# Where a decoder kernel loads the four matrices of its decaying average

## The diff under test

The tiles of `DecayWeights` are reserved at the beginning of the feed-forward, ahead of its first half, rather than ahead of its second, and the semaphore of their loads lives for the whole feed-forward. SyncE issues two matrices in step 8 and two in step 9 of the first half, the steps after that of the last tile, rather than one in each of the steps 2 to 5 of the second half. The small vectors and the first columns of the decaying average stay where they were.

```diff
@@ quantised_feed_forward
         eps = sb("eps", [P, FROWS])
         hid = sb("hid", [P, 2, IB, FCOLS])
         banks = ps("banks", [P, 8, 512])
+        decay.reserve()
+        decay_here = sem("decay_here")
@@ first half, SyncE, step(n)
                         if second:
                             sp.dma_start(raw_down[:], w["down"].rearrange("(b p) n -> p b n", p=P)).then_inc(down_here, 16)
+                        if isinstance(n.index, int) and n.index in (FSTEPS, FSTEPS + 1):
+                            for i in (2 * (n.index - FSTEPS), 2 * (n.index - FSTEPS) + 1):
+                                decay.load_matrix(sp, i, decay_here)
                         t = n.back(2)
@@ between the halves
-        decay.reserve()
         with ExitStack() as ctx2:
             m2 = Memory(nc, ctx2, "ffnd")
@@
-            decay_here = sem2("decay_here")
             PARTS = 2
@@ second half, SyncE, step(n)
-                        if isinstance(n.index, int) and 2 <= n.index < 6:
-                            decay.load_matrix(sp, n.index - 2, decay_here)
                         if isinstance(n.index, int) and n.index == FSTEPS:
                             decay.load_vectors(sp, decay_here)
```

## The computation

```python
def _act_fake_quant(x, clip_factor):
    scale = jax.nn.sigmoid(clip_factor) * jnp.max(jnp.abs(x)) / QMAX
    return jnp.clip(_ste_round(x / scale), -QMAX - 1.0, QMAX) * scale
...
# L0_ffn: x is (2, 2048, 512), w_gate and w_up (1408, 512), w_down (512, 1408)
h = _act_fake_quant(jax.nn.silu(gate) * up, clip_down[0])      # needs the maximum over all of h
return jnp.einsum('bsi,hi->bsh', h, _weight_fake_quant(w_down))
...
# L1_attn, the decaying average
xk = x * time_mix_k + x_prev * (1.0 - time_mix_k)              # xv and xr likewise
k = jnp.einsum('bth,oh->bto', xk, W_k)
v = jnp.einsum('bth,oh->bto', xv, W_v)
r = jax.nn.sigmoid(jnp.einsum('bth,oh->bto', xr, W_r))
wkv = _wkv_full(k, v, time_decay, time_first)
out = jnp.einsum('bth,oh->bto', r * wkv, W_o)                  # W_k, W_v, W_r, W_o are 512 x 512
```

## Baseline

| | before |
|---|---|
| median of 3 runs | 2869.26 us (2867.5 to 2869.38) |
| the profiled execution: its own time | 2872.21 us |
| the profiled execution: its span | 2870.4 us |
| TensorE matmul busy in the span | 2562.2 us (89%) |
| VectorE busy | 2227.8 us (78%) |
| ScalarE busy | 1417.2 us (49%) |
| GpSimd busy | 507.3 us (18%) |
| HBM read and written | 136.18 MB and 92.80 MB |

### Its profile

One profiled execution on the slowest core, in us unless ns is written; L12 is line 12 of the kernel. 1 busy time (PEld: TensorE's weight loads), 2 busy tenths in 40 slices (PEclk: granted clock), 3 DMA queues, 4 the chain that ended last, 5 costly groups with the idle time before them and its releaser, 6 DMA issues. The chain is left out here.

```text
span 2870.4 us, 83037 instructions
## 1 busy us (share of the span) xinstructions
PE 2562.2 (89%) x35314; PEld 1807.5 (63%) x35336; DVE 2227.8 (78%) x4028; ACT 1417.2 (49%) x2561; POOL 507.3 (18%) x661
## 2 busy tenths in 40 slices
PE   6788988988997879999999987897689999988998
PEld 5666666666675556777677754443367777765665
DVE  3898998889998528888888774977678888871886
ACT  7667657776676112323333223545356666641454
POOL 2223322332223110000000000005401111120122
PEclk9899999999998879999999999999889999998999
DMA  2000111111111221121221114529941212123332
GB/s 87 19 17 33 55 41 33 33 49 39 40 33 64 97 82 53 52 74 52 74 67 47 43 59 158 187 77 337 301 133 55 78 59 89 59 74 97 123 115 77
DMA packets 172717, 234.24 MB, mean 82 GB/s; under 512 B 17858, under 2 KB 94018, under 8 KB 171332
## 3 DMA queue, kind: packets, MB, share of 16 engines
q1 hardware_dynamic: 172356, 229.01, 24.4%
HBM read 136.18 MB, written 92.80 MB: 80 GB/s over the span
## 5 line engine op out<-in xcount | busy, mean ns | idle before, releaser
L600 PE MATMUL delta_banks<-both_columns,both_mats 128*128 128x256 f32 x1536 | 388.8, 398 | 4.4 <-ACT both_line L844 3.4
L600 PEld LDWEIGHTS delta_banks<-both_columns,both_mats 128*128 128x128 f32 x1536 | 283.1, 194 | 49.6 <-ACT both_line L844 6.3
L862 ACT ACTIVATE both_product<-both_line,delta_conv_w 128x256 f32<-128x256 f32 x576 | 248.6, 496 | 9.7 <-DVE both_conv L1071 8.7
L1475 PE MATMUL ctxatt_banks<-both_product,ctxatt_oT 128*128 128x512 f32 x512 | 228.4, 599 | 4.9 <-DVE ctxatt_norm_y L1588 4.9
L1436 PE MATMUL ctxatt_banks<-both_line,both_mats 128*128 128x256 f32 x960 | 221.4, 384 | 1.1 <-SPq L1387 1.1
L1436 PEld LDWEIGHTS ctxatt_banks<-both_line,both_mats 128*128 128x128 f32 x960 | 180.6, 193 | 24.6 <-SPq L1387 1.4
L1131 DVE TENSOR_TENSOR delta_t_sys<-delta_t_sys,delta_squares 128x30 f32<-128x30 f32 (+14 forms) x480 | 171.6, 357 | 16.5
L1128 DVE TENSOR_TENSOR delta_squares<-delta_t_sys 128x30 f32<-128x30 f32 (+14 forms) x480 | 169.9, 354 | 12.5 <-issue 0.2
L844 ACT ACTIVATE both_line<-delta_banks,delta_proj_b 128x256 f32<-128x256 f32 x192 | 88.0, 458 | 170.6 <-PE delta_banks L600 170.6
L1475 PEld LDWEIGHTS ctxatt_banks<-both_product,ctxatt_oT 128*128 128x128 f32 x512 | 95.3, 191 | 115.5 <-issue 109.0
L1522 ACT ACTIVATE ctxatt_probsT<-ctxatt_banks 128x512 f32<-128x512 f32 x128 | 69.5, 594 | 189.1 <-PE ctxatt_banks L1457 189.0
(11 more groups left out here) (358 smaller groups left out, 5820.6 us busy)
## 6 DMA issues: line engine op xcount, KB each, us to landing
h<-ffn_hid SPq DMA_DIRECT2D x66, 256.0 KB, 2.0
ffn_hid<-h SPq DMA_DIRECT2D x6, 1536.0 KB
both_columns<-xT SPq DMA_DIRECT2D x16, 512.0 KB, 4.9
delta_x<-x SPq DMA_DIRECT2D x16, 512.0 KB, 3.7
xT<-delta_newT SPq DMA_DIRECT2D x16, 512.0 KB, 3.0
x<-delta_new SPq DMA_DIRECT2D x16, 512.0 KB, 4.7
both_line<-xT SPq DMA_DIRECT2D x16, 512.0 KB, 5.9
ctxatt_x<-x SPq DMA_DIRECT2D x16, 512.0 KB, 5.1
```

Of the source, the lines that this page charges most:

```text
L600: mm = pe.matmul(b_proj[:, p % 2, 0:B * P], wT[NAMES[i]][:, k, g * P:(g + 1) * P], xT_sb[:, n.parity, k], start=k == 0, stop=k == KB - 1)
L862: made = act.activation(slot(n, i)[:, j - 1, g].rearrange("p (b t) -> p b t", b=B), line[:, i, g, :, j:j + P], ACT.Copy, scale=conv_w[:, i ...
L1475: mm = pe.matmul(b_o[:], oT[:, b, k, :], wo[:, k, :], start=k == 0, stop=k == PAIRS - 1)
```

## Expected

The second half of the feed-forward was taken as bound by its transfers. Of 10.7 to 12.2 us of transfer time for 4.2 MB, 9 us were taken off: 2869.3 - 9 = 2860 us, range 2854 to 2867 us.

## Timing with the edit

New time over old: 0.9977, so close to no change.

| | before | after |
|---|---|---|
| median of 20 runs each | 2867.99 us (2861.33 to 2874.36) | 2861.58 us (2856.65 to 2867.66) |
| ratio of after to before | | 0.9977, 95% interval 0.997 to 0.9985 |
| the profiled execution: its own time | 2872.21 us | 2865.40 us |
| the profiled execution: its span | 2870.4 us | 2863.5 us |
| HBM read and written | 136.18 and 92.80 MB | 136.18 and 92.80 MB |

The account below looks back on a forecast made before the run.

Parts of the forecast that it names:

- Bound by transfers: Second half of the feed-forward: DMA engines busy all the time at 392 and 345 GB/s, engines waiting for transfers.
- No cost at the end of the first half: Near 1900 us, DMA engines idle: four matrices need about 12 us, some 40 us are left, no cost expected.
- The size of the term: Second half of the feed-forward: taking out four matrices, about 4.2 MB, saves 10.7 to 12.2 us of transfer time.
- The discount: Second half: VectorE limits some tiles and first tiles stay in SBUF, so 9 of about 11 us come back.
- The strongest way to the other side: Second half: VectorE-ScalarE-TensorE chain paces tiles, shorter queue only idles longer; time stays about 2868 us (within 0.2%: 0.23).

Follow-up runs that it names:

- the first comparison: The kernel after the change against the kernel before it, 20 runs each: median 2861.58 us against 2867.99 us, ratio 0.9977.
- the second one: The kernel after the change run once more, unaltered, beside other variants on one chip, against the kernel before: ratio 0.997, interval 0.9954 to 0.9985.

## Review

### Why the prediction was right, and where it was off

The prediction was 2860 us, 9 us less than the 2869.3 us that it had for before, in a range of 2854 to 2867 us. Measured were 2861.58 us, 6.4 us less than the 2867.99 us of before in the longer series. It gave 0.74 to a gain of over 0.2%: the gain was 0.23%, with an interval of 0.15 to 0.30%, so this came out narrowly.

The main cause. The second half of the feed-forward is limited by its queue of transfers, and the change takes 4.2 MB out of its queue. The stretch from its first rounding to the decaying average's first matmul took 152.1 and 149.5 us in two traces of before, and 140.3 and 139.5 us in two of after: 10.9 us less in the mean. With the four matrices loaded early and then again in the second half, the stretch was 148.5 us and the kernel's time was back at 1.0003 of before. So it is the load in the second half that cost.

Bound by transfers: right. The prediction read this from a DMA share of 1.05 and 1.06 and from the engines' waits for transfers. With eight loads of 1 MB in the second half the stretch grew to 157.6 us, and the kernel to 1.0032 of before. With all four at the end of the half the tiles ran as fast as after the change (105.8 us from the first to the last matmul by the down weights, 105.7 us after), but the tail, from the last of these matmuls to the first of the decaying average, grew from 28.1 to 38.5 us, since the last stores stood behind the matrices. What counts by these runs is how much the queue must move by the end of the half, and not which tile waits for it.

What these runs don't separate is why a load in the full queue costs. Before the change, issuing the four matrices held SyncE for 10.7 us (1.45, 0.83, 3.35 and 5.08 us), about as much as the stretch gained; at the end of the first half the same four issues took 2.5 us. So an issue's length goes, in the main, with the state of the queue. But all the loads were of one size and form and issued by SyncE, so bytes, the number of transfers and SyncE's time are not told apart.

No cost at the end of the first half: right, as far as the runs show. The prediction argued from a DMA share of 0.00 and a busy TensorE from 1900 to 1925 us, and from some 12 us that four matrices need. After the change, the first is issued at 1896.65 us and all are moved by 1910 us, about 13 us later; TensorE is busy 24.89 of 25 us, and the first half's gate matmuls take 158.3 us from first to last, as before.

The size of the term: right to about 1 us. It was 10.7 to 12.2 us by the 345 and 392 GB/s of two windows, and 10.9 us were measured, 9.2 to 12.6 us by pairs of single traces. The Trainium skill, page "DMA: Bandwidth & Descriptors", section "Specifications", gives about 358 GB/s as the HBM limit of one core, half of what its HBM stack gives, which by an estimate from that figure makes 11.7 us of 4.2 MB. The traces lie on both sides of it: full windows show 331 to 392 GB/s, so it was no upper limit here. The cost was not in proportion to the bytes, either: two matrices left in the second half cost 3.8 us, and eight loads 17.7 us.

The discount: no reason for it shows, and that the total came near is in part luck. The prediction held back some 2 us because VectorE would become the limit of some tiles and because the first tiles are kept in SBUF. The stretch gave the full term, so nothing to speak of was held back there. VectorE did come near: after the change it is busy 22.71, 23.52 and 22.84 of 25 us in the three windows from 1975 to 2050 us. And by one trace the last two of the four matrices were worth less than the first two: with two of them left in the second half the stretch was 143.7 us, between about 150 us with four and 140 us with none.

Part of the stretch's gain is missing later. From the decaying average's first matmul to the first turning matmul of the last stage, 567.5 and 566.0 us passed in the two traces of before, and 568.8 and 569.1 us in those of after. From the stretch's beginning to that point the sum is 719.6 and 715.5 us before, 709.1 and 708.6 us after: 8.7 us less in the mean. Behind that point all four take 208.9 to 209.0 us. That the change itself cost these 2 us is not shown: with nothing loaded early and all four matrices at the end of the half, where nothing was gained, the same way took 568.5 us, with eight loads in the half 568.5 us, and with four early and four late 563.6 us.

The forecast of 9 us lies just above the 4.3 to 8.6 us of the first comparison, and inside the second one, which gave 0.997, about 8.6 us, with an interval of 0.9954 to 0.9985. The 8.7 us of four traces, the 6.4 us of the medians and these 8.6 us are one effect as far as the scatter allows. The scatter comes largely from elsewhere: the delta-rule attention, which the change does not touch, started its last output matmul between 1050.7 and 1058.6 us in eight traces.

The strongest way to the other side fell: had the tiles been paced by the chain from VectorE through ScalarE to TensorE, with the waits for transfers beside it, the shorter queue would have changed nothing. But GpSimd's wait for residual rows went from 19.1 to 3.0 us, and the matmuls by the down weights take 105.7 us from first to last and not 115.9 us.

What stays open is why the decaying average took about 2 us more in the traces of after. Part of the difference lies in its opening, where TensorE was granted less of its clock. Busy time by window for the first 20 us from its first matmul (TensorE's matmuls and weight loads, VectorE, ScalarE, GpSimd, then TensorE's granted clock, DMA share, GB/s), before:

```profile
2094.00:2114.00 20.00, 19.96 (x83) 17.28 (x84) 14.93 (x30) 15.39 (x34) 1.17 (x6) 0.89 0.89 291
```

and after:

```profile
2085.70:2105.70 20.00, 20.00 (x79) 17.15 (x80) 14.09 (x28) 14.55 (x33) 1.17 (x6) 0.85 0.90 292
```

The granted clock is 0.89 before and 0.85 after (0.93 and 0.85 in the second traces), a mean of its two levels, 1.2 and 2.4 GHz; ahead of the opening TensorE had been idle, 19.1 us in the trace of before and 16.4 us in that of after, with a granted clock of 0.50, the lower level, in 10 us of it. The matmuls by the second matrix begin 9.1 us after the first before the change, and 9.9 us after it. By the last matmul with `wkT` the difference is 0.8 to 1.6 us, and the rest comes behind it. The lower clock is not tied to the gain: with all four matrices at the end of the half, and with eight loads in it, the opening shows 0.86 as well.

### What to carry to other kernels

Price a load by the queue it stands in: in a stretch where the DMA engines are always busy and engines wait for them, 4.2 MB cost 10.9 us here (1.8 to 2.6 us per MB over all the loads tried), and where they were idle beside a busy TensorE, no cost showed. When a load can move, move it out of the full stretch, not to its end: at the end the same bytes held up the last stores, and the tail grew by 10.4 us. Then cut the span at fixed instructions and compare the cuts, since a gain of 10 us in one stretch can be half hidden by scatter in another.

The Trainium skill, page "DMA: Bandwidth & Descriptors", section "Issuing engines are not separate DMA queues", says that loads issued by another engine run on the same 16 DMA engines; by that, another issuer would not have freed the full stretch. No run here shows it.

### What the runs showed of the hardware

SyncE's issues grew longer while the queue was full. In the timeline of after (start, duration, issue, count), the issue of two hidden loads took 2.69 us at the beginning of the second half (DMA share 0.48 from 1940 to 1950 us) and 7.80 us later (share 1.06 from 2000 to 2025 us), and that of two residual loads 5.53 us:

```profile
1948.39 2.69 SPq L2035 DMA_DIRECT2D ffn_hid<-h  x2
...
2019.88 7.80 SPq L2035 DMA_DIRECT2D ffn_hid<-h  x2
...
2037.70 5.53 SPq L2040 DMA_DIRECT2D ffnd_x<-x  x2
```

At the end of the first half, with the queue nearly empty, the issue of one matrix took 0.40 to 1.05 us; in the second half before the change it took 0.83 to 5.08 us. A full window does not lengthen every issue: two residual loads at 1965.11 us took 0.88 us at a share of 0.98. Where issues grow, an engine that issues many transfers in program order is late for what comes next on it; this is argued from the timeline, and no run isolates it.

The scatter of a stage whose code is unchanged was larger than the 4 us or so expected: 7.9 us between eight traces at about 1055 us, which is more than the 6.4 us by which the medians moved.
